# Expert products of a mixture-of-experts layer in 64x64 tiles of TensorE

**Profiler page.** How to read it: one execution, slowest core, us unless ns; L and a number is a source line. 1 busy time by engine, 2 the same in 40 slices (tenths; PEclk the granted TensorE clock), 3 DMA queues, 4 the chain that set the end, 5 groups by cost and what they waited for, 6 DMA issues and landing times.

```text
span 342.9 us, 7539 instructions
## 1 busy us (share of the span) xinstructions
PE 295.4 (86%) x2868; PEld 153.3 (45%) x2868; DVE 233.0 (68%) x726; ACT 207.5 (61%) x299; POOL 147.5 (43%) x124
## 2 busy tenths in 40 slices
PE   0557414997999998999999998999999999999992
PEld 0536313653445553555455544545455444444431
DVE  5998575848987879988947567658574846551423
ACT  1263443764777697667676895576657666666550
POOL 4460504244648134753473145614731582441143
PEclk9999655998999999999999999999999999999996
DMA  3960000036008200550145011901370146109011
GB/s 80 227 139 2 2 0 0 4 96 155 2 4 201 50 2 31 129 124 2 32 121 130 3 32 47 203 3 32 85 169 0 32 102 149 32 4 242 5 33 31
DMA packets 17308, 23.44 MB, mean 68 GB/s; under 512 B 4836, under 2 KB 12664, under 8 KB 17272
## 3 DMA queue, kind: packets, MB, share of 16 engines
q1 hardware_dynamic: 16504, 22.87, 28.3%
q10 hardware_dynamic: 768, 0.09, 0.2%
HBM read 20.59 MB, written 2.36 MB: 67 GB/s over the span
## 4 chain that ended last, share of the span: by engine, by line
PE 63%; DVE 5%; issue 4%; POOL 2%; ACT 2%; POOLq 1%; DVEq 0%; ACTq 0%
PE bank L780 27%; PE bank L794 26%; PE bank L736 2%; PE bank L715 2%; POOL acc L393 2%; PE bank L664 1%; PE bank L690 1%; DVE wy L1145 1%; PE bank L750 1%; PE bank L810 1%; ACT L498 1%; PE bank L758 1%; ACT h L574 1%; DVE idx L1103 1%; DVE out_s L1163 1%
## 5 line engine op out<-in xcount | busy, mean ns | idle before, releaser
L574 ACT ACTIVATE h<-bank,b_c 128x1024 f32<-128x1024 f32 x128 | 142.6, 1117 | 77.1 <-PE bank L780 76.4
L794 PE MATMUL bank<-h,w_s 128*64 128x512 f32 x512 | 130.6, 592 | 1.4 <-DVE acc L1145 1.4
L393 POOL TENSOR_TENSOR acc<-acc,wy 128x512 f32<-128x512 f32 x48 | 62.6, 1304 | 136.5 <-DVE wy L1145 136.5
L780 PE MATMUL bank<-xt,w_hi 128*64 128x512 f16 x512 | 99.3, 384 | 0.0
L780 PE MATMUL bank<-xt,w_lo 128*64 128x512 f16 x512 | 98.8, 382 | 0.0
L1145 DVE SCALAR_TENSOR_TENSOR wy<-bank,b_c,wdb 128x512 f32<-128x512 f32 x48 | 35.9, 748 | 40.1 <-PE bank L794 40.0
L794 PEld LDWEIGHTS bank<-h,w_s 128*64 128x64 f32 x512 | 36.1, 137 | 26.2 <-issue 2.4
L780 PEld LDWEIGHTS bank<-xt,w_lo 128*64 128x64 f16 x512 | 29.4, 111 | 36.6 <-issue 23.2
L780 PEld LDWEIGHTS bank<-xt,w_hi 128*64 128x64 f16 x512 | 29.4, 111 | 35.9 <-issue 21.2
L900 DVE BATCH_NORM_STATS2 st<-x 128x6 f32<-128x64 f32 x128 | 17.7, 211 | 6.0 <-POOL x L378 5.0
L357 POOL TENSOR_TENSOR x<-x,bw 128x512 f32<-128x512 f32 x8 | 11.4, 1440 | 20.4 <-DVE xc L922 18.3
(11 more groups left out here) (134 smaller groups left out, 440.7 us busy)
## 6 DMA issues: line engine op xcount, KB each, us to landing
wdb<-wd_rows SPq DMA_DIRECT2D x64, 256.0 KB, 5.6
out_dram<-out_s SPq DMA_DIRECT2D x8, 256.0 KB, 2.3
w<-in_L_ffn_W_dram SPq DMA_DIRECT2D x2, 512.0 KB, 6.4
x<-in_x_dram SPq DMA_DIRECT2D x2, 256.0 KB, 3.5
x<-in_x_dram SPq DMA_DIRECT2D x1, 512.0 KB, 3.7
w_s<-in_L_ffn_W_dram SPq DMA_DIRECT2D x1, 512.0 KB, 6.7
wd_rows<-wdt SPq DMA_DIRECT2D x8, 32.0 KB, 1.8
w_vbd<-in_L_conv_W_in_dram ACTq DMA_DIRECT2D x2, 36.0 KB, 3.1
```

Source lines behind the costliest of these rows:

```text
L393: pool.tensor_tensor(to, to, wy[unit % WBUFS][:, :], ALU.add).then_inc(S["acc_added"], 1)
L574: act.activation(h32[n % BUFS][:, :], z_p[n % 2][:, :], ACT.Gelu, bias=b_c[:, block:block + 1], scale=1.0 / WSCALE).then_inc(S["h_ready"], 1)
L780: ins = pe.matmul(z_p[n % 2][rows, 512 * k:512 * k + 512], w[:, cols], xt[g % 2][:, 512 * k:512 * k + 512], start=(w is w1_hi), stop=(w is ...
L794: ins = pe.matmul(y_p[half][side * C:(side + 1) * C, :], w2_s[:, hidden_block(n), :], h32[n % BUFS][:, half * HALF:(half + 1) * HALF], sta ...
```

**Old kernel.**

- time, median of 3: 343.33 us (342.57 to 343.72)
- the profiled execution: its time, its span: 344.82 us, 342.9 us
- TensorE busy: 295.4 us (86%)
- VectorE busy: 233.0 us (68%)
- ScalarE busy: 207.5 us (61%)
- GpSimd busy: 147.5 us (43%)
- chain that ended last, by engine: TensorE 63%, VectorE 5%, issue 4%
- chain, by line: L780 (first product) 27%, L794 (second product) 26%
- mean granted clock of TensorE: 0.953

**Reference program.**

```python
x = x + conv_branch(layernorm(x))          # projections, a small state per image, a norm, a projection back
t = x.reshape(32, 256, 64)
n = layernorm(t)
logits = n @ Wg + bg                       # 8 experts, top 2, softmax over the two
w = dense weights, zero but for the two    # [tokens, 8]
out = 0
for e in range(8):
    h = gelu(n @ W1[e] + b1[e])            # first product, 64 -> 256
    out += w[:, e:e+1] * (h @ W2[e] + b2[e])   # second product, 256 -> 64
x = (t + out).reshape(x.shape)
```

**Patch.** Both products of the experts go in four tiles of 64x64. For the first, `xt` now holds tokens 0 to 511 of a group in partitions 0 to 63 and tokens 512 to 1,023 in partitions 64 to 127, each with its high part in columns 0 to 511 and its low part in 512 to 1,023; three products are taken (high by high, low by high, high by low). The second product of a unit takes its contraction rows 0 to 63 in one phase and rows 64 to 127 in the next, beside the first rows of the next unit, which is in the other bank. Two first products are issued, then one phase. The `h` buffers go from 8 to 10, and weighing and adding come two steps later in the loops of VectorE and GpSimd. The gate weights are laid out as a block of zeros and weights, zeroed by GpSimd first.

```diff
@@ -35,7 +35,7 @@
 
 PAIRS = EXPERTS // 2
 SIDES = (slice(0, C), slice(C, P))
-BUFS = 8
+BUFS = 10
...
@@ -296,9 +297,10 @@
             sp.dma_start(b_r[UNITS:UNITS + PAIRS, :], b2.rearrange("(p s) d -> p (s d)", s=2)).then_inc(conv_loaded, 16)
             sp.wait_ge(conv_loaded, N_CONV)
             load_x(2)
+            sp.wait_ge(wg_zero, 1)
             for half in range(2):
                 rows = slice(half * C, (half + 1) * C)
-                sp.dma_start(wg2[rows, :], Wg).then_inc(ffn_loaded, 16)
+                sp.dma_start(wg2[rows, half * EXPERTS:(half + 1) * EXPERTS], Wg).then_inc(ffn_loaded, 16)
                 sp.dma_start(w1_2[rows, :].rearrange("p (e h) -> p e h", e=EXPERTS),
                              W1.rearrange("e d h -> d e h")).then_inc(ffn_loaded, 16)
             load_x(4)
...
@@ -410,7 +413,7 @@
 
             for n in range(GROUPS * UNITS + 2 * LAG):
                 g, c = n // UNITS, n % UNITS
-                unit = n - LAG - 3
+                unit = n - LAG - 5
                 if unit >= 0 and unit % 2 == 0 and unit // 2 % 8 >= 2 and unit // 2 < 8 * GROUPS:
                     add_unit(unit // 2)
...
@@ -746,17 +749,21 @@
                 if g > 0:
                     pe.wait_ge(S["wdt_sbuf"], g)
                 for t in range(TILES):
-                    for rows in SIDES:
-                        ins = pe.transpose(xt_p[rows, t * P:(t + 1) * P], xs[:, t, rows], ident16[:, :])
+                    for part, cols in enumerate(SIDES):
+                        to = part * HALF + t % HT * P
+                        ins = pe.transpose(xt_p[SIDES[t // HT], to:to + P], xs[:, t, cols], ident16[:, :])
                 ins.then_inc(S["xt_psum"], 1)
 
             def logits(g):
 
                 pe.wait_ge(S["xt_sbuf"], g + 1)
-                for t in range(TILES):
-                    for w in (wg_hi, wg_lo):
-                        ins = pe.matmul(gate_bank(g)[:, t * EXPERTS:(t + 1) * EXPERTS], xt[g % 2][:, t * P:(t + 1) * P],
-                                        w[:, :], start=(t == 0 and w is wg_hi), stop=True, skip_group_check=True)
+                gates = gate_bank(g)[:, 0:TILES * EXPERTS].rearrange("p (s t e) -> p s t e", s=2, t=HT)
+                for t in range(HT):
+                    for part, w in ((0, wg_hi), (0, wg_lo), (1, wg_hi)):
+                        at = part * HALF + t * P
+                        ins = pe.matmul(gates[:, :, t, :], xt[g % 2][:, at:at + P],
+                                        w[:, :].rearrange("p (s e) -> p s e", s=2), start=(t == 0 and part == 0 and w is wg_hi),
+                                        stop=True, skip_group_check=True)
                 ins.then_inc(S["logits_psum"], 1)
 
             def turn_weights(g):
...
@@ -769,31 +776,44 @@
 
             def first_product(n):
 
+
                 g, block = n // UNITS, hidden_block(n)
                 if n >= 2:
                     pe.wait_ge(S["h_ready"], n - 1)
-                for k in range(GT // 512):
-                    for w in (w1_hi, w1_lo):
-                        for side in range(2):
-                            rows = slice(side * C, (side + 1) * C)
-                            cols = slice(block * P + side * C, block * P + (side + 1) * C)
-                            ins = pe.matmul(z_p[n % 2][rows, 512 * k:512 * k + 512], w[:, cols],
-                                            xt[g % 2][:, 512 * k:512 * k + 512], start=(w is w1_hi),
-                                            stop=(w is w1_lo))
+                for part, w in ((0, w1_hi), (1, w1_hi), (0, w1_lo)):
+                    for side in range(2):
+                        cols = slice(block * P + side * C, block * P + (side + 1) * C)
+                        for k, rows in enumerate(SIDES):
+                            ins = pe.matmul(z_p[n % 2][SIDES[side], HALF * k:HALF * (k + 1)], w[rows, cols],
+                                            xt[g % 2][rows, HALF * part:HALF * (part + 1)],
+                                            start=(part == 0 and w is w1_hi), stop=(w is w1_lo))
                 ins.then_inc(S["z_psum"], 1)
 
-            def second_piece(q):
-
-                pair, half, cc = q // 4, q % 4 // 2, q % 2
-                unit = 2 * pair + half
-                pe.wait_ge(S["h_ready"], 4 * pair + 2 * cc + 2)
-                if cc == 0 and unit >= 2:
-                    pe.wait_ge(S["weighed"], unit - 1)
-                for side in range(2):
-                    n = 4 * pair + 2 * cc + side
-                    ins = pe.matmul(y_p[half][side * C:(side + 1) * C, :], w2_s[:, hidden_block(n), :],
-                                    h32[n % BUFS][:, half * HALF:(half + 1) * HALF], start=(cc == 0), stop=(cc == 1))
-                ins.then_inc(S["y_piece"], 1)
+            def second_product(unit):
+
+
+
+                now, last = unit < UNITS // 2 * GROUPS, unit - 1
+                if now:
+                    pe.wait_ge(S["h_ready"], 4 * (unit // 2) + 4)
+                    if unit >= 2:
+                        pe.wait_ge(S["weighed"], unit - 1)
+                if last >= 0:
+                    pe.wait_ge(y_upper, unit)
+                for cc in range(2):
+                    for side in range(2):
+                        for at, rows in ((unit, SIDES[0]), (last, SIDES[1])):
+                            if at < 0 or at == UNITS // 2 * GROUPS:
+                                continue
+                            n, half = 4 * (at // 2) + 2 * cc + side, at % 2
+                            ins = pe.matmul(y_p[half][SIDES[side], :], w2_s[rows, hidden_block(n), :],
+                                            h32[n % BUFS][rows, half * HALF:(half + 1) * HALF],
+                                            start=(cc == 0 and at == unit), stop=(cc == 1 and at == last),
+                                            skip_group_check=True)
+                            if at == last and side == 1:
+                                ins.then_inc(S["y_piece"], 1)
+                            if at == unit and side == 1 and cc == 1:
+                                ins.then_inc(y_upper, 1)
 
             def turn_back(g):
 
...
@@ -840,14 +860,15 @@
             pe.wait_ge(w_split, 1)
             pe.wait_ge(S["vbd_sbuf"], part_count(FRONT - 1, 2))
             pe.wait_ge(S["xt_sbuf"], 1)
-            for n in range(GROUPS * UNITS + LAG):
+            for n in range(GROUPS * UNITS + LAG + 2):
                 g, c = n // UNITS, n % UNITS
-                if n < GROUPS * UNITS:
+                if n % 2 == 0 and n < GROUPS * UNITS:
                     first_product(n)
+                    first_product(n + 1)
                 if n == LAG + 2:
                     pe.wait_ge(S["wdt_sbuf"], 1)
-                if n >= LAG:
-                    second_piece(n - LAG)
+                if n % 2 == 0 and n >= LAG:
+                    second_product((n - LAG) // 2)
                 if n == 0:
                     logits(0)
                 if n < 2:
...
@@ -1196,9 +1217,9 @@
             project_turn(4, False)
             split_inputs(4)
 
-            for n in range(GROUPS * UNITS + LAG + 2):
+            for n in range(GROUPS * UNITS + LAG + 4):
                 g, c = n // UNITS, n % UNITS
-                unit = n - LAG - 2
+                unit = n - LAG - 4
                 if g + 1 < GROUPS and c == 8:
                     ffn_norm(g + 1)
                     ffn_split(g + 1)
```

More of the change, by code:

```diff
@@ L89, in build @@
         bg_b = sb("bg_b", [P, EXPERTS])
-        wg2 = sb("wg2", [P, EXPERTS])
+        wg2 = sb("wg2", [P, 2 * EXPERTS])
         w1_2 = sb("w1_2", [P, EXPERTS * HIDDEN])
@@ L96, in build @@
         w1_lo = sb("w1_lo", [P, EXPERTS * HIDDEN], F16)
-        wg_hi = sb("wg_hi", [P, EXPERTS], F16)
-        wg_lo = sb("wg_lo", [P, EXPERTS], F16)
+        wg_hi = sb("wg_hi", [P, 2 * EXPERTS], F16)
+        wg_lo = sb("wg_lo", [P, 2 * EXPERTS], F16)
         wc_pad = sb("wc_pad", [C, IMAGES, P])
@@ L188, in build @@
         conv_loaded, ffn_loaded = sem("conv_loaded"), sem("ffn_loaded")
-        wc_zero, consts, ident_zero, ident_ready = (
-            sem("wc_zero"), sem("consts"), sem("ident_zero"), sem("ident_ready"))
+        wg_zero, wc_zero, consts, ident_zero, ident_ready = (
+            sem("wg_zero"), sem("wc_zero"), sem("consts"), sem("ident_zero"), sem("ident_ready"))
         ident16_ready = sem("ident16_ready")
         wd_stored = sem("wd_stored")
+        y_upper = sem("y_upper")
         wd_spread = [sem(f"wd_spread{p}") for p in range(PAIRS)]
@@ L334, in _ @@
             pool.memset(ident[:, :], 0.0).then_inc(ident_zero, 1)
+            pool.memset(wg2[:, :], 0.0).then_inc(wg_zero, 1)
             pool.memset(ones[:, :], 1.0).then_inc(consts, 1)
```

**Effect.** Run time went up by 2.6%.

The changed kernel takes 352.11 us (351.92 to 352.51) against 343.52 us (342.57 to 343.77) of the kernel before, measured beside it. The ratio is 1.026, with an interval of 1.0235 to 1.0279, so it is 8.6 us slower. The profiled execution has a span of 350.6 us, and its mean granted clock is 0.940.

What follows compares the result with a forecast made beforehand. TensorE was taken to set the pace of the long expert work. 27.5 us gained, less 3 for the flip, 1.7 for the end and 10 for waits, gave a gain near 13 us: 330.5 us, between 319 and 342.

Steps and rivals of the forecast that it cites:

- The gain of the first product: Expert work on TensorE: three slots for four if four 64x64 tiles run together, 0.215 us less per product, 27.5 us in all.
- The other way that I had feared: Expert first products: 64x64 tiles not four at a time or loading weights serially, 0.95 us each, ending near 360 us; slower 0.10.
- the sum: Whole kernel: 27.5 - 3 - 1.7 - 10, a gain near 13 us.
- Waiting for the weighing: TensorE between expert phases waits on busy VectorE: about 2 us per early group, 1 us per later one, some 10 us.
- The flip: Flip into xt: eight transposes in a row on one side may double its 0.45 us, 3 us over eight groups.
- The end: End of the expert work: the last unit's lower rows need a phase of their own, 1.7 us.
- The chance of 0.10 for slower: Whole kernel: the chance given to a slower result, beside 0.86 for faster by over 0.3% and 0.04 for within it.
- The first terms: Start of the forecast sum: 27.5 us gained on first products, 3 us lost on the flip into xt.

**Why the kernel got slower, and where the prediction failed.**

The main cause: the second product, in phases that carry the upper rows of one unit beside the lower rows of the last, leaves VectorE only two first products, 1.3 us, to weigh a unit before TensorE needs its bank (an accumulator that the weighing empties). Where VectorE had other instructions ahead of the weighing, and stood waiting for another engine in one of them, TensorE waited too: four times, for 2.6 to 5.9 us, and behind three of these waits it ran below full clock. With nothing changed but instructions of VectorE moved behind the weighing, the kernel took 339.2 us in place of 352.1. With the second product back in 128x64 tiles, which leaves the bank free for 4.3 us as before the change, it took 335.3 us, faster than the 343.5 us of the kernel before.

**The gain of the first product: right.** I expected three slots of 0.215 us for four, 27.5 us over 128 products. The trace shows four 64x64 tiles at once, 0.645 us a product instead of 0.86, and a second product that stays at 0.86 us for half a phase. The other way that I had feared, tiles that don't run together at 0.95 us a product, did not happen. The Trainium skill, "TensorEngine Tiling (Array Packing)", section "Overview", gives up to twice the speed for a small dimension of 64 or less. Here a first product goes from four slots to three, since three part products are formed in place of four.

**The change of tiling: left out of the sum.** The convolution work stays in 128-row tiles, and every change from one tile shape to another costs time. A phase takes 1.72 us ahead of another 64x64 matmul and 1.81 us ahead of a 128-row one. With one first product and one 128x64 piece of the second in turns, instead of two and two, the same work made 127 round trips between 64-row and 128-row tiles instead of 64 and took 14.3 us more, 0.227 us each. The kernel before had 31 changes in its expert work, between 128x64 and 128x128 tiles, and the changed kernel has 111, so 80 changes or 40 round trips are new: about 9 us (estimate: 40 x 0.227), which the sum had at nothing. The Trainium skill, "TensorEngine Tiling (Array Packing)", section "Tiling Modes", says that changing the mode, and not just the tile, drains TensorE. The trace agrees, for a change of the columns alone too: in the kernel before, a piece of the second product takes 0.86 us ahead of a 128x64 matmul and 0.95 us ahead of a 128x128 one.

**Waiting for the weighing: the short time of the bank was right, the reason and the size were wrong.** I expected TensorE to wait because VectorE has much work, about 2 us in each early group and 1 us in each later one, 10 us in all. What is left for it after the other terms is some 19 us (estimate: 8.6 + 27.5 - 9 - 2.7 - 5.2). The traces give about the same size: the idle time ahead of the second product grew by 18.0 us, of which 1.9 stand at the end, and the slow phases below add 4.6. They show it in four places and not spread by VectorE's load: 5.93, 3.27, 3.27 and 2.63 us, two of them after 200 us, where VectorE has less to do. Before each, an instruction ahead of the weighing in VectorE's queue had waited for another engine: 4.22 us for GpSimd, 1.95 and 2.83 us for ScalarE, 2.84 us for GpSimd. Elsewhere 4.5 us of vector work between two weighings cost TensorE no wait (136.85 to 141.82 us, where TensorE had other work).

The waits brought a second cost that the sum lacked: the phases after three of them took 3.69, 3.00 and 3.62 us in place of 1.89, 4.6 us in all. In the 5 us without work the granted clock was 0.83, and it was 0.50 (1.2 GHz) in the next 5 us. Some of that the kernel before had paid near the same place, with 0.68 from 80 to 85 us. Two moves together took 12.9 us back: the norm and split of the next group behind the weighing, and the instructions that wait for ScalarE behind the next one. The share of each was not measured by itself.

**The flip: about right.** I allowed 3 us for eight transposes in a row on one side. It takes 0.79 us (in the run with the second product in 128x64 tiles, 284.10 minus 283.31) in place of 0.45 (227.81 minus 227.36 before), 2.7 us over eight. About 0.1 us of each may be the change of tiling behind it.

**The end: 1.7 us forecast, 5.2 us measured.** From the last first product to the end of the span it is 12.3 us before (342.9 minus 330.64) and 17.5 us after (350.6 minus 333.09). Behind the last first product the changed kernel has four phases in a row, the last with half the matmuls (the 24 of the last row below are two phases), and the two in the middle wait 0.94 us each for the weighing:

```profile
333.09 1.93 PE L809 MATMUL bank<-h,w_s 64*64 64x512 f32 x16
335.95 1.95 PE L809 MATMUL bank<-h,w_s 64*64 64x512 f32 x16 [0.94 <-DVE wy L1166]
338.84 3.94 PE L809 MATMUL bank<-h,w_s 64*64 64x512 f32 x24 [0.94 <-DVE wy L1166]
```

Four phases of 1.72 us are 6.9 us (estimate), where the kernel before had five pieces, 4.3 us; with 1.9 us of waits that is 4.5 of the 5.2. I had counted only the lone last phase.

So the failed steps are the changes of tiling, about 9 us that the sum lacked, and the waits with the end, sized at 11.7 us where they took about 24. Together they turn a forecast gain of 13 us into a loss of 8.6. The chance of 0.10 for slower was too small.

The first terms are checked by the run with the second product in 128x64 tiles, which has no such waits and no extra phases. It has 147 changes of tile shape, 58 round trips more than the kernel before: 343.5 - 27.5 + 58 x 0.227 + 2.7 is 331.9 us, and it took 335.3. Which of its terms holds the last 3.4 us stays open.

**What to carry to other kernels.**

When a change shortens TensorE's work, count again how long a buffer stays free for the engine that empties it: here 4.3 us became 1.3 us, and the order of the other engine's queue, which had cost at most 1.4 us of waiting before, decided 13 us. Look in that queue for instructions that themselves wait for a third engine, and not only for its amount of work. A finer tiling pays where its matmuls stand in long runs; count the changes of tile shape, those that were there before too, at some 0.23 us a round trip in this kernel. A long wait of TensorE can cost more than its length, as three of four did here, so look at the duration of the first instruction behind it.

**What the runs showed of the hardware.**

- A wait is named by what the profile can see. "Issue" stood before phases that started 0.1 us after a weighing ended, so the other engine's timeline has to be read beside it.
- The granted clock fell during a stretch of 5 us in which TensorE had no work (0.83), and was 0.50 in the 5 us after it; waits of 3.27 us were followed by slow phases too (3.00 and 3.62 us), and waits of 2.63 us and, with VectorE's queue reordered, 1.12 us were followed by phases at full clock (1.95 us each).
- Changing between 64-row and 128-row tiles costs both ways. With the second product in 128x64 tiles and the two products in turns, the last four float16 matmuls held TensorE for 0.32 us in place of 0.215 in front of the float32 piece, and on the way back the piece held it for 1.01 us in place of 0.86.
- Changing the columns alone costs too: in the kernel before, a 128x64 piece held TensorE for 0.95 us ahead of a 128x128 matmul, and for 0.86 us ahead of a 128x64 one.
